# Moving the second half of dt's softplus from VectorE to GpSimd in a fused Mamba-2 and ternary FFN kernel

**Profiler page.** The page is one execution under the profiler, slowest core; times in us unless marked ns, Lnnn a source line. Parts: engine busy times, 40 slices in busy tenths (PEclk is TensorE's granted clock), DMA queues, the critical chain, the costliest instruction groups (busy, mean ns, idle before and its releaser), DMA issues.

```text
span 1625.2 us, 21765 instructions
## 1 busy us (share of the span) xinstructions
PE 1546.9 (95%) x8114; PEld 812.0 (50%) x8114; DVE 1197.0 (74%) x2046; ACT 696.5 (43%) x1079; POOL 403.5 (25%) x415
## 2 busy tenths in 40 slices
PE   5769999999999999999999999999999999999998
PEld 2535554455445554455544555455454555445543
DVE  6988885878758786687867787587875778667555
ACT  5776653335423453334533254234533245333222
POOL 1025200451004500263001620045100550026201
PEclk9889999999999999999999999999999999999999
DMA  7135101122011210112010210112201121002200
GB/s 274 52 131 142 34 7 41 27 52 40 1 40 41 51 27 5 37 46 59 14 40 17 62 34 7 40 27 52 40 1 41 46 51 23 15 1 52 66 1 26
DMA packets 126984, 71.61 MB, mean 44 GB/s; under 512 B 108960, under 2 KB 109472, under 8 KB 125856
## 3 DMA queue, kind: packets, MB, share of 16 engines
q1 hardware_dynamic: 126880, 70.23, 16.4%
HBM read 36.26 MB, written 8.39 MB: 27 GB/s over the span
## 4 chain that ended last, share of the span: by engine, by line
PE 81%; DVE 12%; ACT 3%; issue 2%; SPq 1%; DMA 1%; POOL 0%; DVEq 0%; ACTq 0%; POOLq 0%
PE psF L775 24%; PE psM L614 20%; PE psF L788 12%; PE psM L762 8%; PE psM L751 7%; PE psM L741 2%; PE psF L762 2%; PE psM L730 2%; PE psM L670 2%; PE psF L719 1%; DVE work L1088 1%; DVE work L1133 1%; DVE work L1171 1%; DVE work L1165 1%; ACT hid L1396 1%
## 5 line engine op out<-in xcount | busy, mean ns | idle before, releaser
L775 PE MATMUL psF<-x1T,Wup 128*128 128x512 f16 (+2 forms) x1040 | 238.9, 372 | 4.2 <-DVE work L1165 2.7
L775 PE MATMUL psF<-x1T,Wgate 128*128 128x512 f16 (+2 forms) x1040 | 238.8, 372 | 0.0
L788 PE MATMUL psF<-Wdown,hid 128*128 128x512 fp8e4 x1024 | 228.7, 379 | 0.8 <-DVE hid L1175 0.8
L614 PE MATMUL psM<-uTs,Win 128*128 128x512 f16 x960 | 217.7, 382 | 7.9 <-DVE Win L904 4.2
L1175 DVE TENSOR_TENSOR hid<-work,hid 128x512 f16<-128x512 f32 x128 | 98.1, 766 | 136.8 <-ACT hid L1396 136.8
L1469 POOL TENSOR_TENSOR work<-xtok,dts 128x1024 f32<-128x1024 f32 x28 | 53.4, 1907 | 584.9 <-ACT xtok L1321 584.9
L614 PE MATMUL psM<-Win,uTs 128*128 128x512 f16 (+1 forms) x1152 | 191.9, 314 | 4.8 <-ACT xtok L1321 4.8
L1019 DVE SCALAR_TENSOR_TENSOR work<-work,cw 128x512 f32<-128x512 f32 x240 | 179.8, 749 | 5.7
L1405 ACT ACTIVATE work<-psF,wsc 128x512 f32<-128x512 f32 x126 | 86.6, 688 | 208.6 <-PE psF L775 207.7
L775 PEld LDWEIGHTS psF<-x1T,Wgate 128*128 128x128 fp8e4 x1040 | 100.6, 98 | 117.2
L788 PEld LDWEIGHTS psF<-Wdown,hid 128*128 128x128 f16 x1024 | 99.6, 98 | 118.2 <-DVE hid L1175 4.1
(11 more groups left out here) (201 smaller groups left out, 2262.4 us busy)
## 6 DMA issues: line engine op xcount, KB each, us to landing
uTf<-in_uT SPq DMA_DIRECT2D x8, 1024.0 KB, 5.6
res<-in_u SPq DMA_DIRECT2D x32, 256.0 KB, 3.2
out_y<-x SPq DMA_DIRECT2D x32, 256.0 KB, 2.4
hid<-in_W_inT SPq DMA_DIRECT2D x4, 512.0 KB, 8.3
work<-in_W_inT SPq DMA_DIRECT2D x1, 2048.0 KB, 9.5
hid<-in_W_upT SPq DMA_DIRECT2D x2, 1024.0 KB, 5.7
hid<-in_W_gateT SPq DMA_DIRECT2D x2, 1024.0 KB, 6.4
hid<-in_W_downT SPq DMA_DIRECT2D x2, 1024.0 KB, 6.6
```

The costliest lines, as they stand in the source:

```text
L614: i = mm(bank, w if channels_out else x, x if channels_out else w, start=(kd == 0 and wi == ui), stop=(kd == KD - 1 and wi == 1))
L775: ins = mm(bank[:, a:b], Wm[:, kd, e * P:(e + 1) * P], x1T[:, i, kd, a:b], start=(kd == 0 and i == 0), stop=(kd == KD - 1 and i == 1))
L788: ins = mm(bank[:, :], hid[:, i, n, c * P:(c + 1) * P], Wdown[:, h * EH + n, :], start=(n == 0 and i == 0), stop=(n == EH - 1 and i == 1))
```

**Starting point.**

- time, median of 3: 1629.13 us (1626.23 to 1630.52)
- the profiled execution: 1626.43 us, its span 1625.2 us
- TensorE busy: 1546.9 us, 95% of the span
- VectorE busy: 1197.0 us, 74%, 2046 instructions
- ScalarE busy: 696.5 us, 43%
- GpSimd busy: 403.5 us, 25%, 415 instructions
- chain that ended last: PE 81%, DVE 12%, ACT 3%

**Computes.**

```python
zxbcdt = u @ W_in.T                       # z, xBC and 16 columns of dt
xBC = silu(causal_conv4(xBC) + conv_b)    # gives x, B, C
dt = softplus(dt + dt_bias)               # the part that the change touches
A = -exp(A_log)
dA_cs = cumsum(dt * A)                    # inside a chunk
L = exp(segment differences of dA_cs)
y = (C B^T * L * dt) x + state part + Dp * x
x1 = layernorm(u + rmsnorm(y * silu(z)) @ W_out.T)
out = layernorm(x1 + (silu(x1 Wup) * (x1 Wgate)) @ Wdown)
```

**Patch.**

`dt_second` leaves VectorE's program and joins GpSimd's, in all eight tiles. VectorE did it in 14 instructions, GpSimd does it in 22, since each fused step (add, then multiply) is written as two; all but a few wait for the one before. GpSimd's list gives the step its nominal place (no offset is added). `dt_first` on VectorE gains a wait for the `a_done` of the tile before.

```diff
             def dt_first(t):
                 bank = bank_of["dtp", t]
                 ve.wait_ge(sem["dtp_full"], t + 1)
+                ve.wait_ge(sem["a_done"], t)
...
-            def dt_second(t):
-                ve.wait_ge(sem["dt_q"], t + 1)
-                then(v.tensor_scalar(pl, q2, 1.0 / 15, None, ALU.mult))
-                for odd in (13, 11, 9, 7, 5, 3):
-                    then(v.scalar_tensor_tensor(pl, pl, 1.0 / odd, q2, ALU.add, ALU.mult))
-                then(v.scalar_tensor_tensor(pl, pl, 1.0, s_, ALU.add, ALU.mult))
-                then(v.tensor_scalar(pl, pl, 2.0, None, ALU.mult))
-                then(v.scalar_tensor_tensor(dt, raw, 0.0, pl, ALU.max, ALU.add))
-                ve.wait_ge(sem["dec_full"], t)
-                then(v.tensor_tensor(by_chunk(a), by_chunk(dt), bc(negA[:, :]), ALU.mult))
-                then(v.tensor_scalar(low, a, A_FLOOR, None, ALU.max))
-                ve.wait_ge(sem["x1_raw"], NC * t)
-                low4 = by_chunk(low).unsqueeze(2).broadcast_to([P, NC, 4, H])
-                did(v.tensor_scalar(a_rep[:, :, 0, :, :], low4, 1.0, None, ALU.mult))
-                v.tensor_scalar(a_rep[:, :, 1, :, :], low4, -1.0, None, ALU.mult).then_inc(sem["a_done"], 1)
...
+            def dt_second(t):
+                po.wait_ge(sem["dt_q"], t + 1)
+                po.wait_ge(sem["small_done"], 3)
+                then(g.tensor_scalar(pl, q2, 1.0 / 15, None, ALU.mult))
+                for odd in (13, 11, 9, 7, 5, 3):
+                    then(g.tensor_scalar(pl, pl, 1.0 / odd, None, ALU.add))
+                    then(g.tensor_tensor(pl, pl, q2, ALU.mult))
+                then(g.tensor_scalar(pl, pl, 1.0, None, ALU.add))
+                then(g.tensor_tensor(pl, pl, s_, ALU.mult))
+                own.did(g.tensor_scalar(dt, raw, 0.0, None, ALU.max))
+                then(g.tensor_scalar(pl, pl, 2.0, None, ALU.mult))
+                then(g.tensor_tensor(dt, dt, pl, ALU.add))
+                po.wait_ge(sem["dec_full"], t)
+                then(g.tensor_tensor(by_chunk(a), by_chunk(dt), bc(negA[:, :]), ALU.mult))
+                then(g.tensor_scalar(low, a, A_FLOOR, None, ALU.max))
+                po.wait_ge(sem["x1_raw"], NC * t)
+                low4 = by_chunk(low).unsqueeze(2).broadcast_to([P, NC, 4, H])
+                own.did(g.tensor_scalar(a_rep[:, :, 0, :, :], low4, 1.0, None, ALU.mult))
+                g.tensor_scalar(a_rep[:, :, 1, :, :], low4, -1.0, None, ALU.mult).then_inc(sem["a_done"], 1)
```

More of the change, by code:

```diff
@@ L799, in tensor_program, with by_chunk, bc @@
                 does[what](*at_)
+        raw, low, e, s_, q2, pl, dt, a, dldt = (dts[:, i, :] for i in range(9))
+        def by_chunk(x):
+            return x.rearrange("p (c h) -> p c h", c=NC)
+        def bc(x):
+            return x.unsqueeze(1).broadcast_to([P, NC, H])
         def vector_program():
@@ L962, in scale_z @@
                 v.tensor_scalar(half, uall, Z_INV, 0.5 / U_TOP, ALU.mult, ALU.mult).then_inc(sem["half"], 1)
[L964 to L970, removed]
             def dt_first(t):
@@ L1200, in vector_program @@
             does = dict(setup=setup, xw=xw, inw=inw, outw=outw, ffw=ffw, ffw_end=ffw_end, u_scale=u_scale, u_split=u_split,
-                        scale_z=scale_z, conv=conv, silu=silu, dt_first=dt_first, dt_second=dt_second, cs=cs_,
+                        scale_z=scale_z, conv=conv, silu=silu, dt_first=dt_first, cs=cs_,
                         cs_split=cs_split, dec=dec_, cb=cb_,
@@ L1518, in ffn_last @@
                 row_scale(t, c, "out_mv", "out_nm")
-            does = dict(setup=setup, fresh=fresh, xs=xs_,
+            does = dict(setup=setup, dt_second=dt_second, fresh=fresh, xs=xs_,
                         new_state=new_state, skip=skip, rms=rms, project=project_out, ffn_last=ffn_last)
```

**Forecast.** TensorE was taken to bound tiles 1 to 7, VectorE only the first 125 us. Minus 1.5 us in tile 0 and minus 0.5 us elsewhere gave about minus 2 us: 1627 us, 8 times in 10 between 1621 and 1633.

**Outcome.** Change in run time: +0.18%.

The kernel became slower by a little: 1631.32 us (median of 17, 1629.37 to 1633.81) against 1628.76 us for before, run beside it (median of 17, 1626.10 to 1632.46). The ratio is 1.0018, 95% interval 1.0011 to 1.0025. That is 2.5 us of loss, well under half of the spread of single runs (6.4 us for before), and clear only because there are many. The time lies inside the predicted 1621 to 1633 us; what came out the other way is the direction, for about 2 us of gain were forecast. The profiled execution took 1630.16 us, its span 1628.9 us.

What follows compares the result with a forecast made beforehand.

Steps and rivals of the forecast that it cites:

- about 2 us of gain: Whole kernel: minus 1.5 us in tile 0 and minus 0.5 us in the others, within the spread of the times.
- the price of a GpSimd instruction: GpSimd's 22 dependent instructions: 0.4 us for 64 elements, 0.6 us per copy, some 9 us; nothing later waits.
- my rival to the forecast: GpSimd steps of 0.65 us or held up by VectorE: TensorE stands in tile 0, about 1637 us; slower: chance 0.13.
- In the other tiles TensorE never waited for dt: Last tile: dt ready near 1371.2 us, taken by TensorE at 1376.75 us, so no wait.
- The expected gain in tile 0, minus 1.5 us: Tile 0, VectorE's next convolution: input there at 55.8 us, so about 1.5 to 2 of 3.5 us come back.
- In tiles 1 to 7, minus 0.5 us: Tiles 1 to 7: VectorE has slack and TensorE hides its saving; 0 to 1 us back, summed as minus 0.5 us.
- the 28 us: VectorE, all tiles: fourteen instructions taken out per tile, 3.5 us each tile, 28 us in all.

**Why the prediction was wrong.**

**The main cause.** In tile 0 dt is ready too late for TensorE, and the measured loss comes from there. GpSimd needs 13.0 us for the 22 dependent instructions, where VectorE finished 14 of them at 57.4 us. TensorE stands 3.79 us for it, from 62.60 us on, and ScalarE's cast of the running sums, with the weight loading queued behind it, stands 3.5 us for TensorE. With tile 0's series put back on VectorE and the other seven tiles left on GpSimd the ratio to before is 1.0000 (0.9989 to 1.0011). With tile 0 alone on GpSimd it is 1.0004 in one set of runs and 1.0018 in another, where the whole change gave 1.0019 on the same chip. With eight more instructions in tile 0 it is 1.0047. In the profiled executions of the kernels before and after, TensorE is 2.28 us behind at 319 us and 2.29 us behind at 1558 us, so tiles 1 to 7 added nothing.

**The step that failed: the price of a GpSimd instruction.** I estimated 0.4 us for 64 elements and 0.6 us for each copy, some 9 us, with dt ready near 62.4 us and TensorE not waiting. The term came to 13.0 us, 0.59 us each in the mean. For GpSimd running undisturbed my price was only a little low: a step takes 0.32 to 0.39 us and 0.08 us pass before the next, and a copy takes 0.85 us. Beside steps of VectorE that read two operands from SBUF, such as its convolution's, a GpSimd step takes 0.5 to 0.83 us. In tile 0 this befell 8 of the 22 and cost 2.7 us. By my estimate from these rows an undisturbed series would have taken 10.3 us, 1.1 us more than mine, and TensorE would still have stood about 1 us: it came for dt at 62.60 us, and not at 63.12 us as before, since VectorE's steps ahead of it were earlier too. The timeline of GpSimd in the last tile, kernel after, shows both:

```profile
1365.37 0.65 POOL L1447 TENSOR_TENSOR dts<-dts 128x64 f32<-128x64 f32 x1
...
1366.10 0.75 POOL L1446 TENSOR_SCALAR dts<-dts 128x64 f32<-128x64 f32 x1
...
1370.93 0.32 POOL L1447 TENSOR_TENSOR dts<-dts 128x64 f32<-128x64 f32 x1
...
1371.35 0.37 POOL L1446 TENSOR_SCALAR dts<-dts 128x64 f32<-128x64 f32 x1
```

The first two run beside VectorE's convolution (first row below) and the two-operand step behind it, the last two beside the other rows below, which read one operand from PSUM:

```profile
1364.31 2.31 DVE L1004 SCALAR_TENSOR_TENSOR work<-work,cw 128x512 f32<-128x512 f32 x3
...
1370.55 0.68 DVE L1150 SCALAR_TENSOR_TENSOR work<-work,psF 128x512 f32<-128x512 f32 x1
...
1371.26 0.69 DVE L1156 SCALAR_TENSOR_TENSOR work<-work,psF 128x512 f32<-128x512 f32 x1
```

The Trainium skill gives a reason, in "SBUF — State Buffer", section "SBUF: two separate sides": VectorE and GpSimd share one pair of ports, as an exclusive lock for a whole instruction, and a VectorE operation takes it when it has two SBUF inputs. The trace agrees in the times, 0.5 to 0.83 us beside the two-input steps and 0.32 to 0.37 us beside those with a PSUM input; the lock itself no run here shows. That VectorE's work could hold up GpSimd's on the shared memory was my rival to the forecast, and I gave all that is slower a chance of only 0.13: VectorE is busy for three quarters of the span, so a series cannot expect to run alone.

**The price of that rival was too high.** The rival said that at 14 us or more TensorE would stand 4 us or more in tile 0 and a little in each other tile, at 1637 us. The wait in tile 0 was right (3.79 us) and the total was not: the waits behind dt in tile 0 had slack, and of the 3.3 us by which dt came later, 1.06 us were left at 94 us (TensorE's first z projection at 94.63 us, 93.57 us before). In the other tiles TensorE never waited for dt, as I had said, though the series was over only 1.3 us ahead of need in the last tile where I had counted on 5.5 us.

**The expected gain in tile 0, minus 1.5 us, came to 0.9 us and was lost behind the wait.** The convolution's input was not complete at 55.8 us: ScalarE makes it in two instructions, and I read only the first (55.10 us, 0.68 us long); the second ended at 56.45 us. So the convolution steps began at 56.72 us and not at 57.59 us, where some 1.5 us had been counted on.

**In tiles 1 to 7, minus 0.5 us, nothing came.** VectorE works less, but TensorE's waits there did not get shorter for it: its seven waits for a feed-forward sum of VectorE's, the largest group, come to 13.7 us in the kernel before and in the kernel after:

```profile
PE psF L719 <- DVE x L1191: 13.7, 7, 2.2
```

```profile
PE psF L719 <- DVE x L1176: 13.7, 7, 2.2
```

With those seven tiles alone moved the time is that of before. Only 19.1 us and not 28 us left VectorE's busy time: the 28 us held the gaps between dependent instructions, whose own durations add up to 25.5 us, and the steps left behind have grown by 4 us, the small copies ahead of the convolutions most (12.9 us to 15.2 us in all; beside the series in the last tile the silu's 0.68 us is 0.72 to 0.81 us).

**The clock.** Runs of one kernel differ with TensorE's mean granted clock. Compared at equal mean clock, by one slope through all runs, some 0.7 us of the 2.5 us are left, and the rest goes with a lower mean clock (0.9874 against 0.9888). How much of that follows from TensorE's waiting is open. With a wait of 8.23 us (eight more instructions in tile 0) the clock is at 1.2 GHz for 30.7 us between 40 and 105 us, against 23.9 us in the kernel before; but in the profiled execution of the change itself it is 23.9 us too, and such falls also come in runs of the kernel before, in other numbers from run to run. With tile 0's series cut short to 14 instructions TensorE did not wait, and the ratio of 1.0006 (0.9996 to 1.0015) cannot tell whether the whole loss went.

**What to carry to other kernels.**

Moving a chain of dependent small steps from VectorE to GpSimd is priced by its latency, steps times the time of one *while VectorE works*, and not by the busy time that VectorE gets back; look for the tile with the least gap between the chain's start and its use, here tile 0 with 9.8 us against 14.6 us in the last. Where one tile's gap is too short, leave that tile on VectorE: here that removes the loss. Nothing is gained from the others either, as what VectorE saved there did not shorten TensorE's waits. Read an instruction's input from its last producer, not its first.

**What the runs showed of the hardware.**

- A GpSimd instruction on 128x64 float32 takes 0.32 us (two inputs) or 0.37 us (one) undisturbed, and up to 0.66 and 0.92 us beside VectorE's instructions; over the eight tiles of the kernel after the medians are 0.51 and 0.69 us.
- The 128x256 copies took 0.85 to 1.10 us on GpSimd, 0.29 us on VectorE.
- Between runs of the kernel before the time moved by 6 us in step with a mean granted clock of 0.986 to 0.991. In the profiled executions a stretch of 3.4 us at the 1.2 GHz level cost some 1.6 us: two more of them between tile 1 and tile 7 made 1239.1 us into 1242.4 us. Effects of 0.2% need the clock beside each time to be read at all.
